# A transformer layer on 8 cores: x normalised tile by tile and loaded on two queues, the first queries rotated for one tile first, and unused products ahead of four later waits

### Which function is being tuned?

```python
xn = layernorm(x)                                  # x: 2 x 1024 x 256
# attention: 16 heads in 4 groups; latents of 64 (keys, values) and 192 (queries)
kv_c, q_c = xn @ W_kv_down, xn @ W_q_down
k = [kv_c @ W_k_nope, rope(kv_c @ W_k_rope)];  v = kv_c @ W_v
q = [q_c @ W_q_nope, rope(q_c @ W_q_rope)]
attn = softmax(causal(q @ k.T / sqrt(192))) @ v @ W_o
# feed-forward with dynamic quantisation: the scale of xn is its largest element
h = gelu(quant(xn) @ quant(w1).T * scales + b1);  ffn = quant(h) @ quant(w2).T * scales + b2
out = x + attn + ffn
```

### What does the change do?

x comes from memory in the layout of SBUF (so do the down-projection weights, `W_o`, the own rows of x and the rotation tables, which are merged in pairs). Part 1 of x is loaded on ScalarE's queue instead of behind part 0. VectorE normalises parts 0 and 1, ScalarE no longer takes part 0; TensorE waits for each tile instead of for the part; the two copies of each transposed part go to ScalarE and VectorE. The first scores now stand ahead of `fold` 1 and `kv`, and VectorE rotates the first queries in three groups of tiles (3; 4 to 7; 0 to 2), where the products were taken for all tiles at once. The unused products at the start go from 48 to 40; 14, 12, 12 and 8 unused bf16 products of 128x256 are put ahead of a wait in steps 2, 3, 4 and 26.

```diff
+WARM_TURNS = {2: 14, 3: 12, 10 + 16: 8}
+WARM_JOBS = {("query", (2, 0)): 12}
-FIRST_BANKS = (5, 7, 7, 5, 6, 4, 7, 5, 6)
+FIRST_BANKS = (5, 7, 7, 5, 6, 4, 6, 4, 7)
 # SyncE
             for c, done in ((slice(0, 2), S["x_first"]), (slice(2, PT), x_parts[0])):
-                sp.dma_start(x_sb[:, c, :], x_tok[:, c, :]).then_inc(done, 16)
-            load_x(1)
-            sp.wait_ge(S["x_first"], 16)
-            sp.dma_start(wd[:, :, :], wd_in.rearrange("(k p) n -> p k n", p=P)).then_inc(S["wd_in"], 16)
+                sp.dma_start(x_sb[:, c, :], x[:, c, :]).then_inc(done, 16)
+            sp.dma_start(wd[:, :, :], wd_in).then_inc(S["wd_in"], 16)
 # GpSimd, reciprocal_deviation
-                    pool.wait_ge(S["shift_done"], t)
+                    pool.wait_ge(S["shift_done"], t - 1)
 # ScalarE
+            act.dma_start(x_sb[:, PT:2 * PT, :], x[:, PT:2 * PT, :]).then_inc(x_parts[1], 16)
             def turned_x(t):
-                for k in range(2):
-                    act.wait_ge(S["xt_psum"], 2 * t + k + 1)
-                    act.activation(xt[:, k, t * CH:(t + 1) * CH], bank[2 * t + k], ACT.Copy).then_inc(S["xt_done"], 1)
+                act.wait_ge(S["xt_psum"], t + 1)
+                act.activation(xt[:, 0, t * CH:(t + 1) * CH], bank[2 * t], ACT.Copy).then_inc(S["xt_done"], 1)
-            layernorm(0)
             turned_x(0)
 # VectorE
             def layernorm(t):
                 dve.wait_ge(S["rstd_done"], t + 1)
                 for k in range(PT * t, PT * t + PT):
-                    ins = dve.tensor_scalar(x_sb[:, k, :], x_sb[:, k, :], mv[:, k, 0:1], sm["rstd"][:, k:k + 1],
-                                            ALU.subtract, ALU.mult)
-                ins.then_inc(S["xn_done"], 1)
+                    dve.tensor_scalar(x_sb[:, k, :], x_sb[:, k, :], mv[:, k, 0:1], sm["rstd"][:, k:k + 1],
+                                      ALU.subtract, ALU.mult).then_inc(S["xn_done"], 1)
+            def turned_x(t):
+                dve.wait_ge(S["xt_psum"], t + 1)
+                dve.tensor_copy(xt[:, 1, t * CH:(t + 1) * CH], bank[2 * t + 1]).then_inc(S["xt_dve"], 1)
             statistics(0)
-            shift()
+            layernorm(0)
+            turned_x(0)
             statistics(1)
+            down_copies(0)
             layernorm(1)
-            down_copies(0)
+            turned_x(1)
             down_copies(1)
...
-            def rotate_parts(odd):
+            def rotate_parts(odd, tiles):
+                ts, nt = slice(tiles.start, tiles.stop), len(tiles)
                 i = JOB_AT["query", (0, odd)]
-                src = job_bank(i).rearrange("p (h i t) -> p h i t", h=2, t=OT)
+                src = job_bank(i).rearrange("p (h i t) -> p h i t", h=2, t=OT)[:, :, ts]
...
-                dve.tensor_tensor(dst[rows], src[rows], table(cosq_sb, rows), ALU.mult).then_inc(used(i), 1)
+                ins = dve.tensor_tensor(dst[rows], src[rows], table(cosq_sb, rows), ALU.mult)
+                if tiles.start == 0:
+                    ins.then_inc(used(i), 1)
+                    wait_used(dve, i)
+                else:
+                    ins.then_inc(S["q0_parts"], 1)
+            def rotate_first(tiles, parts):
+                for odd in range(2):
+                    rotate_parts(odd, tiles)
+                dve.wait_ge(S["q0_parts"], parts)
+                rotate_sum(tiles)
             first_keys(0)
-            for odd in range(2):
-                rotate_parts(odd)
-            for odd in range(2):
-                wait_used(dve, JOB_AT["query", (0, odd)])
-            dve.wait_ge(S["q0_parts"], 2)
-            rotate_sum(range(FIRST_TILE, FIRST_TILE + 1))
+            rotate_first(range(FIRST_TILE, FIRST_TILE + 1), 4)
             first_keys(1)
-            rotate_sum(range(FIRST_TILE + 1, NT))
+            rotate_first(range(FIRST_TILE + 1, NT), 8)
             maxima(0)
-            rotate_sum(range(FIRST_TILE))
+            rotate_first(range(FIRST_TILE), 10)
 # TensorE
+            def keep_warm(o, count, src):
+                for _ in range(count):
+                    mm(o[:, 0:2 * P], src[:, 0:P], src[:, 0:2 * P], True, True)
             def turn_x(t):
-                pe.wait_ge(S["xn_done" if t else "xn_act"], 1)
-                for k in range(2):
-                    for i in range(PT):
+                for i in range(PT):
+                    pe.wait_ge(S["xn_done"], PT * t + i + 1)
+                    for k in range(2):
                         ins = pe.transpose(bank[2 * t + k][:, i * P:(i + 1) * P], x_sb[:, PT * t + i, k * P:(k + 1) * P], identf[:, :])
-                    ins.then_inc(S["xt_psum"], 1)
+                ins.then_inc(S["xt_psum"], 1)
...
+                keep_warm(o, WARM_JOBS.get((kind, k), 0), cmask)
...
             def turn_probabilities(n, k):
-                pe.wait_ge(S["ring_read"], n + 1)
                 if before:
                     pe.wait_ge(S[f"pt_in{k}"], before)
+                if k == 0:
+                    keep_warm(turned[0], WARM_TURNS.get(n, 0), cmask)
+                pe.wait_ge(S["ring_read"], n + 1)
...
-            for _ in range(48):
+            for _ in range(40):
                 mm(bank[6][:, 0:2 * P], ones_b[:, 0:P], ones_b[:, :], True, True)
...
             first_keys(1)
+            fill(0)
             for kind, k in (("fold", 1), ("kv", 0)):
                 job(kind, k, JOB_AT[kind, k])
-            fill(0)
```

More of the change, by code:

```diff
@@ L175, in jobs, with build @@
     return [(kind, k, JOB_AT[kind, k]) for p, kind, k in JOBS.get(n, ()) if p == pos]
-def build(nc, x, x_own, wd_in, wkr_in, wk_t, wv_t, wqn_t, wqr, w_o, w1, b1, w2, b2, cos_k, sin_k, cos_q, sin_q, mask, out):
+def build(nc, x, x_own, wd_in, wkr_in, wk_t, wv_t, wqn_t, wqr, w_o, w1, b1, w2, b2, tab_k, tab_q, mask, out):
     with ExitStack() as ctx:
@@ L197, in build @@
         acc = sb("acc", [P, 2, D], F32)
-        cosq_sb = sb("cosq_sb", [P, OWN], F32)
-        sinq_sb = sb("sinq_sb", [P, OWN], F32)
+        tabq = sb("tabq", [P, 2, OWN], F32)
+        cosq_sb, sinq_sb = tabq[:, 0, :], tabq[:, 1, :]
         wv_sb = sb("wv_sb", [P, HKV, LAT], F32)
@@ L234, in build @@
         kt_b = sb("kt_b", [P, 2 * CH], F32, prep)
-        cos_sb = sb("cos_sb", [P, T], F32, prep)
-        sin_sb = sb("sin_sb", [P, T], F32, prep)
+        tab = sb("tab", [P, 2, 2, CH], F32, prep)
         x_sb = sb("x_sb", [P, TT, D], F32, prep)
@@ L271, in build @@
             consts ones_set pool_half mask_set sums_ready var_done rstd_done shift_done xn_done xn_act
-            xt_psum xt_done down_psum down_act down_dve kr_psum kr_prod kr_even kr_odd kr_late lat_copied dve_step pool_step
+            xt_psum xt_done xt_dve down_psum down_act down_dve kr_psum kr_prod kr_even kr_odd kr_late lat_copied dve_step pool_step
             q0_lat q0_parts q0_done q_rotated ring_full ring_read max_done pt_full0 pt_full1 pt_in0 pt_in1 pv_done norm_done recip_done
@@ L338, in _ @@
         def _(sp):
-            x_tok = x.rearrange("(t p) d -> p t d", p=P)
             def load_x(t):
                 c = slice(t * PT, (t + 1) * PT)
-                sp.dma_start(x_sb[:, c, :], x_tok[:, c, :]).then_inc(x_parts[t], 16)
+                sp.dma_start(x_sb[:, c, :], x[:, c, :]).then_inc(x_parts[t], 16)
             def load_wqn(g):
@@ L362, in load_tables @@
             def load_tables(h, done):
-                c = slice(h * CH, (h + 1) * CH)
-                sp.dma_start(cos_sb[:, c], cos_k[:, c]).then_inc(done, 16)
-                sp.dma_start(sin_sb[:, c], sin_k[:, c]).then_inc(done, 16)
+                sp.dma_start(tab[:, h, :, :], tab_k[:, h, :, :]).then_inc(done, 16)
             load_tables(0, S["tab_in"])
-            sp.dma_start(cosq_sb[:, :], cos_q).then_inc(S["tabq_in"], 16)
-            sp.dma_start(sinq_sb[:, :], sin_q).then_inc(S["tabq_in"], 16)
+            sp.dma_start(tabq[:, :, :], tab_q).then_inc(S["tabq_in"], 16)
             sp.dma_start(mask_f[:, :], mask).then_inc(S["mask_in"], 16)
@@ L381, in _ @@
             sp.dma_start(wv_sb[:, :, :], wv_t).then_inc(S["wv_in"], 16)
-            sp.dma_start(acc[:, :, :], x_own.rearrange("(t p) n -> p t n", p=P)).then_inc(S["own_in"], 16)
+            sp.dma_start(acc[:, :, :], x_own).then_inc(S["own_in"], 16)
             sp.wait_ge(S["down_act"], 2)
@@ L391, in _ @@
             sp.wait_ge(S["mask_set"], 1)
-            sp.dma_start(wo_sb[:, :, :], w_o.rearrange("(h p) n -> p h n", p=P)).then_inc(S["wo_in"], 16)
+            sp.dma_start(wo_sb[:, :, :], w_o).then_inc(S["wo_in"], 16)
             for k in range(2):
@@ L441, in rotate @@
                     wait_used(pool, JOB_AT["query", (g, k)])
-                pool.wait_ge(S["tabq_in"], 32)
+                pool.wait_ge(S["tabq_in"], 16)
                 parts = rotation(pool, g, range(FIRST_TILE) if late else range(FIRST_TILE, NT))
@@ L520, in layernorm @@
             def layernorm(t, tiles=range(PT)):
-                act.wait_ge(S["shift_done"], max(t, 1))
```

(80 more changed lines are left out.)

### What did one profiled run look like?

The page is one execution under the profiler, slowest core; times in us unless marked ns, Lnnn a source line. Parts: engine busy times, 40 slices in busy tenths (PEclk is TensorE's granted clock), DMA queues, the critical chain, the costliest instruction groups (busy, mean ns, idle before and its releaser), DMA issues.

```text
span 172.1 us, 2795 instructions; the slowest of 8 cores (166.6 to 172.1 us)
## 1 busy us (share of the span) xinstructions
PE 150.4 (87%) x1026; PEld 96.6 (56%) x1030; DVE 98.4 (57%) x181; ACT 89.5 (52%) x163; POOL 61.4 (36%) x68
## 2 busy tenths in 40 slices
PE   4949996999867699997895999989889998999984
PEld 3835654565533557474474564456346766767662
DVE  0454249804998923766842638888864844483420
ACT  2071504025669631519777459985867543455510
POOL 3220030009999950199920099992000130000000
PEclk9996999579999999999999999999999999999999
DMA  4899999600289060000000000000000000000001
GB/s 120 197 289 307 235 306 296 177 14 0 40 204 298 11 244 4 0 2 0 0 4 0 0 4 0 0 0 0 0 0 4 0 0 6 0 2 4 0 27 34
DMA packets 11197, 12.17 MB, mean 71 GB/s; under 512 B 3760, under 2 KB 9648, under 8 KB 11056
## 3 DMA queue, kind: packets, MB, share of 16 engines
q1 hardware_dynamic: 11184, 12.00, 24.7%
HBM read 11.21 MB, written 0.26 MB: 67 GB/s over the span
## 4 chain that ended last, share of the span: by engine, by line
PE 64%; ACT 10%; POOL 8%; issue 7%; DVE 6%; DMA 3%; SPq 0%; POOLq 0%; DVEq 0%; ACTq 0%
PE psum L886 56%; PE psum L1081 6%; DMA x_sb<-in_x 3%; POOL small L430 2%; ACT p_sb L589 2%; POOL q_swap L312 1%; POOL q_swap L311 1%; POOL q L314 1%; POOL q L313 1%; ACT gelu_win L601 1%; DVE small L772 1%; ACT x_sb L524 1%; ACT w_t L558 1%; ACT pt L329 1%; ACT x_sb L531 1%
## 5 line engine op out<-in xcount | busy, mean ns | idle before, releaser
L886 PE MATMUL psum<-keys,q 128*128 128x512 f32 (+3 forms) x96 | 38.7, 518 | 0.9 <-POOL q L314 0.5
L763 DVE TENSOR_REDUCE small<-psum 128x1 f32<-128x512 f32 (+7 forms) x32 | 23.1, 751 | 25.6 <-PE psum L886 25.4
L589 ACT ACTIVATE p_sb<-psum,small 128x512 f32<-128x512 f32 (+7 forms) x32 | 23.5, 741 | 2.4 <-DVE small L763 2.4
L329 ACT ACTIVATE pt<-psum 128x512 f32<-128x512 f32 x24 | 13.9, 594 | 20.7 <-PE psum L1081 15.4
L772 DVE TENSOR_REDUCE small<-gelu_win 128x1 f32<-128x1024 f32 x16 | 19.0, 1216 | 9.0 <-ACT gelu_win L601 9.0
L1081 PE MATMUL psum<-identf,p_sb 128*128 128x128 f32 x144 | 19.5, 276 | 3.5 <-ACT p_sb L589 3.5
L886 PEld LDWEIGHTS psum<-keys,q 128*128 128x128 f32 x96 | 15.1, 193 | 11.0 <-issue 8.5
L601 ACT ACTIVATE gelu_win<-psum,small 128x1024 f32<-128x1024 f32 x16 | 18.6, 1201 | 4.9 <-PE psum L886 4.4
L1081 PEld LDWEIGHTS psum<-identf,p_sb 128*128 128x128 f32 x144 | 15.9, 141 | 8.7 <-ACT p_sb L589 6.2
L886 PE MATMUL psum<-pt,kv_tok 128*64 128x128 f32 x288 | 17.8, 275 | 0.0
L311 POOL TENSOR_TENSOR q_swap<-q,sinq_sb 32x640 f32<-32x640 f32 (+1 forms) x6 | 7.9, 1322 | 25.5 <-ACT q L547 25.1
(11 more groups left out here) (108 smaller groups left out, 224.4 us busy)
## 6 DMA issues: line engine op xcount, KB each, us to landing
w_raw<-in_w SPq DMA_DIRECT2D x2, 1024.0 KB, 9.3
wo_sb<-in_w_o SPq DMA_DIRECT2D x1, 2048.0 KB, 11.6
x_sb<-in_x SPq DMA_DIRECT2D x3, 512.0 KB, 7.6
wqn<-in_wqn_t SPq DMA_DIRECT2D x4, 384.0 KB, 6.1
wq<-in_wqr SPq DMA_DIRECT2D x4, 192.0 KB, 7.4
x_sb<-in_x SPq DMA_DIRECT2D x2, 256.0 KB, 3.9
cos_sb<-in_cos_k SPq DMA_DIRECT2D x2, 256.0 KB, 6.6
sin_sb<-in_sin_k SPq DMA_DIRECT2D x2, 256.0 KB, 7.0
```

The lines of the kernel that those rows point to most:

```text
L329: eng.activation(dst, src, ACT.Copy).then_inc(S[f"pt_in{k}"], 1)
L589: ins = act.activation(p_sb[m % 2][:, c0:c0 + w], s[:, c0:c0 + w], ACT.Exp, bias=sm["mcol"][:, nb:nb + 1], accum_out=sums_of(n)[:, at:at + 1])
L763: ins = dve.tensor_reduce(sm["mcol"][:, nb:nb + 1], slot[n % 2][:, c0:c0 + w], AX.X, ALU.max, negate=True)
L886: return pe.matmul(dst, lhs, rhs, start=start, stop=stop, skip_group_check=True)
```

### How long did it take before?

| | |
|---|---|
| median of 3 runs | 174.5 us (173.25 to 174.55) |
| the profiled execution's time | 173.88 us |
| span of its slowest core (core 2) | 172.1 us |
| spans of cores 0 to 7 | 168.5, 166.6, 172.1, 168.6, 167.7, 168.6, 168.4, 169.7 us |
| mean granted TensorE clock of cores 0 to 7 | 0.990, 1.000, 0.970, 0.988, 0.999, 0.989, 0.990, 0.980 |
| core 2, TensorE / VectorE / ScalarE / GpSimd busy | 150.4 / 98.4 / 89.5 / 61.4 us |
| core 2, granted clock from 13.0 to 17.2 us | 0.64 |
| core 2, granted clock from 54.4 us to the end | 1.00 |
| TensorE's longest waits (core 2) | 1.8 us for the first rotated queries, 1.6 us for the normalised x, 1.5 us for probabilities |
| parts of x on core 2: tiles 0-1, tiles 2-3, tiles 4-7 there at | 3.9, 5.9, 9.3 us |

### Did it help?

Run time went up by 4.4%.

The kernel after takes 180.0 us (median of 4 runs, 179.89 to 180.2) against 173.88 us before (171.21 to 174.55): a ratio of 1.044 (95% interval 1.039 to 1.049). Some executions of either kernel are slower because the cores of a die show a lower clock, and the ratio compares only the others, so that it is not the quotient of the two medians (1.035). The forecast was 171.5 us.

A forecast was written before the change was run, and what follows sets the result against it. The prediction took TensorE to set the end, busy 150.4 of 172.1 us on the slowest core. Its sum was 174.5 + 0 (down projections) - 0.8 (first scores) - 2.5 (clock) + 0.3 (later products) = 171.5 us, range 168.7 to 174.3.

The forecast's parts named there:

- The second x load shares the DMA engines with the first, which I put at +0.5 us.: Start of the kernel: both halves of x load together from the start, put at +0.5 us.
- The second down projection so starts about when it did.: Second half of x, ready near 15.6 us: its down projection moves by minus 0.5 to plus 1 us.
- A shorter wait should spare most of the dip: minus 2.5 us net.: Clock behind the first scores: most of its dip spared on the slowest core, minus 2.5 us net of a new dip.
- One tile is rotated in 1.5 to 2 us, minus 0.6 to 1 us.: First scores: one tile rotated in 1.5 to 2 us instead of 4.6, about 0.9 us idle left; minus 0.8 in the sum.
- 1.7 us for the first down projection.: First half of x: shift, VectorE's normalisation, hidden transposed tiles and split copies bring its down projection 1.7 us sooner.
- The 46 later products: plus 0.3 us.: Unused products in later waits of 0.8 to 1.5 us: 14 could outlast theirs by 0.6 us; plus 0.3 us.
- The other side named: Strongest way to slower: x 1 us later, VectorE late, clock falls near 13 us and behind first scores: 175.5 us.

### Why was the prediction wrong?

**The main cause.** The change started the load of the second half of x on ScalarE's queue at the same moment as the first half's on SyncE's, and no longer held the weights and tables until the first tiles were there. The first two tiles landed at 5.4 to 7.6 us instead of 3.6 to 4.1 us, and VectorE had the statistics of all four tiles of the first half, which its normalisation waits for, at 9.03 us on the mean of the cores instead of 5.80. The first normalised tile was ready for TensorE only at 10.8 to 11.9 us. TensorE had finished its 40 unused products at 8.1 to 9.1 us, stood idle until then (1.9 to 3.5 us), and its granted clock fell from 1.00 to 0.50 to 0.61 between 13 and 17 us on every core; five of the eight were still at 0.50 from 21 to 25 us. With the loads put back alone the kernel took 173.4 us, a ratio of 1.008 to the kernel before where the full change had 1.044; with the loads alone changed in the kernel before it took 178.6 us, a ratio of 1.037. The order of the loads is thus 3.6 of the 4.4 points; the new order of VectorE's work costs a further 2.1, and what is left of the change gains 1.3. With the weights and tables held again and only the second half of x beside the first, the first tiles still landed at 5.7 to 7.2 us, the statistics were there at 8.14 us and the kernel took 177.8 us, a ratio of 1.027. So about half of the loss by the loads (1.9 of 3.6 points) goes with the second half of x and about half (1.7 points) with the weights and tables, each known to about a point. The Trainium skill, DMA: Bandwidth & Descriptors, section Issuing engines are not separate DMA queues, says that loads started by different engines run on the same 16 DMA engines and interleave. The trace agrees: 512 KB on the second queue beside the first 512 KB delayed the first 256 KB by 2.5 us on the mean.

**"The second x load shares the DMA engines with the first, which I put at +0.5 us."** The mechanism was right and its size was off by five to six times: on the mean of the eight cores the first two tiles came 2.5 us later (6.35 instead of 3.89 us) and the statistics of the whole first half 3.2 us later (9.03 instead of 5.80). The forecast also gave no price to the weights and tables that were no longer held. This term of the sum started the failure.

**"The second down projection so starts about when it did."** It did not. On the mean of the cores the second down projection, behind which the products of the first keys stand, started at 22.38 us instead of 16.32, 6.1 us later where the forecast had at most 1 us; with the loads as before it started at 17.27 us. From the first down projection to the products of the first keys 12.5 us passed on the mean, instead of 6.9. Two causes are in it, and both were measured. First, VectorE takes the second half's statistics only behind the first half's normalisation and copy, and holds its normalisation for the copies of the down projection: with the loads as before and the clock at 1.00, the stretch took 8.9 us, 2.2 us more than the 6.7 us of the kernel before, and TensorE waited 1.64 us in it. With VectorE starting the second half straight behind the first, ScalarE making both copies of the first transposed half, and the loads as before, it took 6.7 to 7.5 us and the kernel 170.5 us, a ratio of 0.987. The forecast had put the second half ready near 15.6 us; the start of its normalisation was at 19.3 us on the slowest core, since the copies it stands behind waited for a down projection at half the clock. Second, the clock: at 1.2 GHz the first down projection took 3.75 us instead of 1.96, and cores at the low clock throughout took 13.5 to 14.0 us for the stretch, about 5 us more than the 8.9.

**"A shorter wait should spare most of the dip: minus 2.5 us net."** The sign was wrong. The forecast looked at the dip behind the first scores, where the clock is low after TensorE's wait for the rotated queries, and allowed 1.5 us for a new one near 13 us. The new one cost about 5 us on the four cores that had it throughout, because all of TensorE's work from 13 to 25 us ran in it. With 64 products at the start instead of 40, so that TensorE was busy until its first tile came on six cores and idle for under 1 us on two, the clock stayed at 1.00 from 13 to 17 us and the kernel took 177.0 us, 3.0 us less, with x as late as ever. It was not the full 5 us, as those two cores dipped from about 19 us on and were the slowest. The Trainium skill, TensorE: Matmul & The Clock Gate, section What's actually happening, says that the gate passes more or fewer clock pulses by how busy the array has lately been; the trace agrees, since that stretch shows 1.00 with the 64 products and 0.50 to 0.61 with the 40.

**"One tile is rotated in 1.5 to 2 us, minus 0.6 to 1 us."** The first tile's rotation took what was forecast (seven operations of 0.21 to 0.28 us, 1.7 us in all), and the first scores start 6.5 us behind the first keys instead of 9.35. But what sets the end is the copy of group 1's queries, from which every core of every run takes 134.4 to 134.8 us to its end. At full clock it starts 14.3 us behind the first keys, against 13.7 us before. Two waits, 1.11 us for the rotated tile and 1.31 us for a PSUM bank that ScalarE empties of `kv`, are 0.57 us more than the single one of 1.85 us. With the scores ahead of `kv`, and group 1's second query product now in the bank of `kv`, that product stands right behind the copy that empties the bank; no run moved it away, so that this wait is read from the trace and not tried. So at full clock this term was plus 0.6 us, not minus 0.8; in return the dip there costs at most 1.6 us (15.9 against 14.3) where it had cost up to 2.9 us (16.6 against 13.7).

**"1.7 us for the first down projection."** Right in sign: with the loads as before it starts at 10.95 us on the mean instead of 12.12, 1.2 us sooner. It is less than 1.7 us because TensorE was then still at its 40 unused products: on seven of eight cores the first transposes start right behind them, though the first tile had been normalised. In the change as it stood the gain was lost to the late tiles.

**"The 46 later products: plus 0.3 us."** They cost and bring nothing that shows: without the 46 unused products in the later steps the kernel took 179.6 us, ratio 1.043 against 1.044.

**The other side named.** Late x, a late second half and a fallen clock were given as the way to 175.5 us. These are the things that happened, but sized at 4.5 us below what they came to, and counted as unlikely (a chance of 0.12 for over 1% slower); late x was put at 1 us where it was 2.5 to 3.2 us.

### What carries over to other kernels?

Load first, and alone, what the first chain waits for: a second queue at the start takes bandwidth from it, and brings nothing if its data are not worked on until later (here they had landed by 8 us and VectorE came to them at 12.8 to 14.2 us). Ask which of several arrivals the chain really waits for: here the fourth tile, not the first. When an arrival moves, ask what TensorE does meanwhile, and price the low clock by all the work that follows at that level, not by the length of the gap. Judge a reordering by the event that sets the end (here the copy of the next queries), not by the one that it advances, and look which bank's reader now stands just ahead of its next writer.

### What did the runs show of the hardware?

A load of 512 KB on a second queue held up the 256 KB issued on the other queue in the same instant by more than an equal share of the bandwidth would explain. With no other load of the core under way the first tiles took 6.4 us from their issue on one core, where they had taken 2.9 to 3.4 us with the second half queued behind them. They were there hardly sooner than the 512 KB, which took 6.7 us. By an equal share they would have come when 512 KB had been moved in all; with the second half queued behind, the first 512 KB were there by 5.5 us on seven of eight cores, and that is the estimate. They came at 5.7 to 7.2 us.

In that run the loads came in pieces of 2 KB on SyncE's queue (a row of two tiles) and of 4 KB on ScalarE's (a row of four). In the layout of the kernel before both come in pieces of 1 KB, and there the same two queues (with the weights under way too) brought the first tiles at 4.4 to 5.6 us and the 512 KB at 5.1 to 8.2 us. This fits queues that take turns piece by piece, so that the larger pieces get the greater share, but piece size was not tried by itself.

Fourteen unused bf16 products of 128x256 took 1.69 us at full clock, 0.12 us each, and in a wait of 1.57 us moved the end by nothing that shows.
